# Attention sweep of a graph layer: masks made in pairs, diagonals on GpSimd, two blocks to a take, sides by a table

**Trace summary.** One profiled execution on the slowest core, in us unless ns is written; L12 is line 12 of the kernel. 1 busy time (PEld: TensorE's weight loads), 2 busy tenths in 40 slices (PEclk: granted clock), 3 DMA queues, 4 the chain that ended last, 5 costly groups with the idle time before them and its releaser, 6 DMA issues. The chain is left out here.

```text
span 2426.4 us, 65437 instructions; the slowest of 8 cores (2410.3 to 2426.4 us)
## 1 busy us (share of the span) xinstructions
PE 2167.1 (89%) x28051; PEld 1904.7 (78%) x28051; DVE 2195.8 (90%) x3472; ACT 1840.6 (76%) x2637; POOL 320.8 (13%) x343
## 2 busy tenths in 40 slices
PE   4099999999999999999999999974699999969999
PEld 4099999999999999999999999974466666644455
DVE  5899999999999999999999999976699999976266
ACT  4499999999999999999999999854466666643122
POOL 0000000000000000000000000002377777730000
PEclk8599999999999999999999999995699999989999
DMA  8566776776766767766766666004000000039600
GB/s 228 168 199 186 195 196 191 197 194 190 205 189 197 202 182 203 192 190 188 208 184 194 208 186 197 23 18 141 0 1 1 1 1 1 1 100 312 212 1 9
DMA packets 125708, 345.43 MB, mean 142 GB/s; under 512 B 12949, under 2 KB 39829, under 8 KB 124138
## 3 DMA queue, kind: packets, MB, share of 16 engines
q1 hardware_dynamic: 121818, 339.46, 48.4%
q10 hardware_dynamic: 3600, 1.79, 0.4%
HBM read 336.35 MB, written 4.85 MB: 141 GB/s over the span
## 5 line engine op out<-in xcount | busy, mean ns | idle before, releaser
L671 ACT ACTIVATE att_side<-gat_left,gat_right 128x1024 fp8e4<-128x1024 f32 x1285 | 1352.7, 1137 | 43.9 <-DVE att_sel L765 43.9
L784 PE MATMUL att_ps_v<-gat_vals,att_sel 128*128 128x132 f16 x16384 | 1133.5, 221 | 114.8 <-DVE att_sel L765 109.0
L784 PEld LDWEIGHTS att_ps_v<-gat_vals,att_sel 128*128 128x128 fp8e4 x16384 | 995.3, 97 | 141.1 <-DVE att_sel L765 138.5
L792 PE MATMUL att_ps_v<-gat_vals,gat_mask 128*128 128x132 f16 x8192 | 695.7, 219 | 0.0
L765 DVE TENSOR_TENSOR att_sel<-att_side,gat_mask 128x1024 uint32<-128x1024 uint32 x512 | 624.1, 1219 | 6.4 <-issue 3.3
L749 DVE TENSOR_SCALAR att_side<-gat_left,att_neg_right 128x1024 uint8<-128x1024 f32 x763 | 549.0, 747 | 0.0
L792 PEld LDWEIGHTS att_ps_v<-gat_vals,gat_mask 128*128 128x128 fp8e4 x8192 | 535.7, 96 | 0.0
L134 DVE TENSOR_SCALAR gat_mask<-gat_adjr 128x1024 uint8<-128x1024 f32 x512 | 352.5, 688 | 18.3 <-DMA gat_adjr<-in_adj_w_dram 14.1
L916 POOL MEMSET ssm_ident<- 128x128 f32 x1 | 0.2, 204 | 1631.8 <-POOLq L606 1631.8
L1298 DVE SCALAR_TENSOR_TENSOR scan_cv<-scan_raw,ssm_cw,scan_cv 128x512 f32<-128x512 f32 x144 | 149.2, 1036 | 10.7 <-ACT scan_raw L1216 8.9
L1696 ACT ACTIVATE gnn_th<-gnn_ps_h 128x512 f32<-128x512 f32 (+1 forms) x48 | 28.6, 595 | 96.7 <-PE gnn_ps_h L1901 94.0
(11 more groups left out here) (289 smaller groups left out, 2283.1 us busy)
## 6 DMA issues: line engine op xcount, KB each, us to landing
gat_adjr<-in_adj_w_dram SPq DMA_DIRECT2D x512, 512.0 KB, 4.5
gnn_adjr<-in_adj_own_dram SPq DMA_DIRECT2D x16, 2048.0 KB, 17.3
gat_left<-left_t SPq DMA_DIRECT2D x120, 128.0 KB, 5.4
gat_mask<-in_x_dram SPq DMA_DIRECT2D x4, 1024.0 KB, 13.0
att_d<-att_att SPq DMA_DIRECT2D x8, 512.0 KB, 6.2
rows_xr<-in_x_dram SPq DMA_DIRECT2D x4, 1024.0 KB, 13.3
gnn_w<-in_w_t_dram SPq DMA_DIRECT2D x2, 1364.0 KB
gat_left<-left_t ACTq DMA_DIRECT2D x8, 128.0 KB, 9.0
```

The source lines that it names most:

```text
L671: op = nc.scalar.activation(side[:, step % SIDE_RING, hh, j % ST, :], left[:, run % 2, hh, :], ACT.Sigmoid, bias=right[:, t, h:h + 1], sca ...
L784: nc.tensor.matmul(ps[:, b, hh * HC:(hh + 1) * HC], sel[:, step % SEL_RING, hh, i, b * P:(b + 1) * P].bitcast(F8), vals[:, k * ST + i, pai ...
L792: return nc.tensor.matmul(ps[:, b, 0:COLS].rearrange("p (h x) -> p h x", h=HP)[:, :, HC // 2:HC], masks.place(mask, w * NT + t).squeeze(1) ...
```

**Timings so far.**

| | us |
|---|---|
| median of 3 runs (2421.49 to 2423.44) | 2423.14 |
| the profiled execution: its time / its span on the slowest core (core 5) | 2428.1 / 2426.4 |
| PE busy (share of the span) | 2167.1 (89%) |
| VectorE busy | 2195.8 (90%) |
| ScalarE busy | 1840.6 (76%) |
| GpSimd busy | 320.8 (13%) |

**Task.**

```python
N, H, D = x.shape[0], 4, 32                       # x (8192, 128), adj (8192, 8192)
h = (logmap0(layernorm(x)) @ W.T).reshape(n, H, D)
e_l = einsum('nhd,hd->nh', h, a_l); e_r = einsum('nhd,hd->nh', h, a_r)
logits = leaky_relu(e_l[:, None, :] + e_r[None, :, :], 0.2)
mask = ((adj + eye(n)) > 0)[:, :, None]
attn = softmax(where(mask, logits, -1e30), axis=1)
out = einsum('ijh,jhd->ihd', attn, h).reshape(n, -1) + bias
x = x + expmap0(silu(out))
```

**Change tried.** Masks in the sweep are made two at a time, every second step, from a ring of four adjacency tiles (three before), with 34 made ahead (33 before). The identity is added to the 64 diagonal tiles by GpSimd and no longer by VectorE. ScalarE takes two blocks with one instruction, behind the sides of step 2 instead of step 1. How many of the four sides of a step VectorE does comes from a table for even runs and one for odd runs: per run 43 (even, 45 before) and 45 (odd, 48 before); run 0 and run 15 keep their totals of 48 and 64.

```diff
-ADJ_RING = 3
-MASKS_BEFORE = 33
-MASK_RING = MASKS_BEFORE + 35
+ADJ_RING = 4
+MASKS_BEFORE = 34
+MASK_RING = MASKS_BEFORE + 34
+TAKEN = 2
...
+    def made(tiles):
+
+        return min(tiles, MASKS_BEFORE) + (max(tiles - MASKS_BEFORE, 0) + ST - 1) // ST
...
-            sp.wait_ge(self.mask_ready, T - ADJ_RING + 1)
+            sp.wait_ge(self.mask_ready, self.made(T - ADJ_RING + 1))
...
-        if w * WT <= t < (w + 1) * WT:
-            diag = self.adjr[:, u, (t - w * WT) * P:(t - w * WT + 1) * P]
-            self.nc.vector.tensor_tensor(diag, diag, ident, ALU.add).then_inc(self.diag_done, 1)
-            self.diagonals += 1
-            dve.wait_ge(self.diag_done, self.diagonals)
-        self.nc.vector.tensor_scalar(mask, self.adjr[:, u, :], 0.0, float(MINUS_ONE),
+    def add_diagonal(self, pool, T, ident):
+
+        at = (T % self.NT - T // self.NT * WT) * P
+        self.landed(pool, T)
+        diag = self.adjr[:, T % ADJ_RING, at:at + P]
+        self.nc.gpsimd.tensor_tensor(diag, diag, ident, ALU.add).then_inc(self.diag_done, 1)
+
+    def make(self, dve, T, mask, tiles=1):
+
+        u = T % ADJ_RING
+        for t in range(T, T + tiles):
+            self.landed(dve, t)
+        if self.on_diagonal(T + tiles - 1):
+            dve.wait_ge(self.diag_done, (T + tiles - 1) % self.NT + 1)
+        self.nc.vector.tensor_scalar(mask.rearrange("p t i -> p (t i)"),
+                                     self.adjr[:, u:u + tiles, :].rearrange("p t i -> p (t i)"), 0.0, float(MINUS_ONE),
                                      ALU.is_gt, ALU.mult).then_inc(self.mask_ready, 1)
...
+EVEN_SIDES = (1, 3, 0, 3, 0, 1, 1, 2, 2, 0, 2, 1, 0, 3, 1, 1, 1, 2, 1, 1, 1, 2, 1, 2, 1, 2, 1, 2, 1, 2, 1, 1)
+ODD_SIDES = (2, 2, 0, 3, 0, 2, 3, 0, 0, 2, 2, 1, 0, 3, 2, 0, 1, 3, 1, 2, 1, 1, 1, 1, 1, 2, 3, 0, 2, 1, 2, 1)
 def sides_on_vector(run, k):
 
     if run == RUNS_WITHOUT_MASKS:
-        return 2
-    if run > 0 and k <= TAKE_AT + 2:
-        return (1, 3, 2, 2)[k]
-    if run > 0 and k - 1 in SUM_AT:
-        return 1
-    if run >= PAIRS and run % PAIRS == 0 and k - 1 in ROWS_AT:
-        return 1
-    return 1 + k % 2
+        return (1, 3, 1, 3)[k] if k < 4 else 2
+    if run == 0:
+        return 1 + k % 2
+    return (EVEN_SIDES, ODD_SIDES)[run % PAIRS][k]
...
-TAKE_AT = 1
+TAKE_AT = 2
...
+            @block.gpsimd
+            def _(pool):
+                for T in range(MASKS_BEFORE, masks.total):
+                    if masks.on_diagonal(T):
+                        masks.add_diagonal(pool, T, ident[:, :])
...
-                def take_block(run, t):
-                    act.wait_ge(block_done, run * WT + t + 1)
-                    nc.scalar.activation(sums[:, t, :], ps[:, t, 0:COLS], ACT.Copy).then_inc(taken, 1)
+                def take_blocks(run, t):
+                    act.wait_ge(block_done, run * WT + t + TAKEN)
+                    nc.scalar.activation(sums[:, t:t + TAKEN, :], ps[:, t:t + TAKEN, 0:COLS], ACT.Copy).then_inc(taken, 1)
...
-                    if MASKS_BEFORE + step < masks.total:
-                        masks.make(dve, MASKS_BEFORE + step, masks.place(mask, MASKS_BEFORE + step).squeeze(1), ident[:, :])
+                    T = MASKS_BEFORE + step - ST + 1
+                    if step % ST == ST - 1 and T < masks.total:
+                        masks.make(dve, T, masks.place(mask, T, ST), ST)
...
-                                pe.wait_ge(taken, (run - 1) * WT + b + 1)
+                                pe.wait_ge(taken, ((run - 1) * WT + b) // TAKEN + 1)
```

More of the change, by code:

```diff
@@ L111, in __init__ @@
         self.mask_ready = s.sem("mask_ready")
-        self.diagonals = 0
     @staticmethod
@@ L116, in place, with on_diagonal @@
         return mask[:, T % MASK_RING:T % MASK_RING + tiles, :]
+    @staticmethod
+    def made(tiles):
+        return min(tiles, MASKS_BEFORE) + (max(tiles - MASKS_BEFORE, 0) + ST - 1) // ST
+    def on_diagonal(self, T):
+        return T // self.NT * WT <= T % self.NT < (T // self.NT + 1) * WT
     def load(self, sp, T):
@@ L120, in load, with landed @@
         if T >= ADJ_RING:
-            sp.wait_ge(self.mask_ready, T - ADJ_RING + 1)
+            sp.wait_ge(self.mask_ready, self.made(T - ADJ_RING + 1))
         sp.dma_start(self.adjr[:, u, :], self.adj_w[T // self.NT, :, T % self.NT, :]).then_inc(self.adj_in[u], 16)
-    def make(self, dve, T, mask, ident):
-        w, t, u = T // self.NT, T % self.NT, T % ADJ_RING
-        dve.wait_ge(self.adj_in[u], 16 * (T // ADJ_RING + 1))
-        if w * WT <= t < (w + 1) * WT:
-            diag = self.adjr[:, u, (t - w * WT) * P:(t - w * WT + 1) * P]
-            self.nc.vector.tensor_tensor(diag, diag, ident, ALU.add).then_inc(self.diag_done, 1)
-            self.diagonals += 1
-            dve.wait_ge(self.diag_done, self.diagonals)
-        self.nc.vector.tensor_scalar(mask, self.adjr[:, u, :], 0.0, float(MINUS_ONE),
+    def landed(self, engine, T):
+        engine.wait_ge(self.adj_in[T % ADJ_RING], 16 * (T // ADJ_RING + 1))
+    def add_diagonal(self, pool, T, ident):
[11 more added lines that the diff above has]
+                                     self.adjr[:, u:u + tiles, :].rearrange("p t i -> p (t i)"), 0.0, float(MINUS_ONE),
                                      ALU.is_gt, ALU.mult).then_inc(self.mask_ready, 1)
@@ L269, in _ @@
                     link(nc.gpsimd.memset(ones[:, :], 1.0))
+                    for T in range(MASKS_BEFORE):
+                        if masks.on_diagonal(T):
+                            masks.add_diagonal(pool, T, ident[:, :])
                 @block.scalar
@@ L349, in fill @@
                         for _ in range(count):
-                            masks.make(dve, made, masks.place(mask, made).squeeze(1), ident[:, :])
+                            masks.make(dve, made, masks.place(mask, made))
                             made += 1
@@ L662, in _ @@
                     mine = [j for j in range(HP * ST) if j not in own_sides(run, k)]
-                    takes = list(range(WT)) if run > 0 and k == TAKE_AT else []
+                    takes = list(range(0, WT, TAKEN)) if run > 0 and k == TAKE_AT else []
                     if takes:
@@ L675, in _ @@
                     for t in takes:
-                        take_block(run - 1, t)
+                        take_blocks(run - 1, t)
                     if w > 0 and pair == 0 and k == TANH_AT:
@@ L681, in _ @@
                 may_take(RUNS - 1)
-                for t in range(WT):
-                    take_block(RUNS - 1, t)
+                for t in range(0, WT, TAKEN):
+                    take_blocks(RUNS - 1, t)
                 take_tanh(NW - 1)
@@ L700, in put_together @@
                     if stage == 0:
-                        dve.wait_ge(taken, (run + 1) * WT)
+                        dve.wait_ge(taken, (run + 1) * WT // TAKEN)
                         link(nc.vector.tensor_tensor(all_parts[:, :, :, 0, :], all_parts[:, :, :, 0, :],
@@ L759, in _ @@
                     if pair == 0:
-                        dve.wait_ge(masks.mask_ready, T + ST)
+                        dve.wait_ge(masks.mask_ready, masks.made(T + ST))
                     if step >= SEL_RING:
```

**Effect.** Faster: a run takes 1.0% less time than it did.

The change makes the kernel faster: its ratio to the kernel before is 0.9895, 95% interval 0.9864 to 0.9927, which is 25 us off 2423 us (18 to 33), to about 2398 us. The profiled execution took 2401.07 us.

The account below looks back on a forecast made before the run. VectorE paced the sweep; after the change it, TensorE and ScalarE need 1351, 1345 and 1368 us, so ScalarE bounds it. With 1 to 1.5% coupling, 1420 us becomes about 1387, a gain of 33: 2390 us, between 2372 and 2412.

Parts of the forecast that it names:

- The side: Whole kernel: faster by over 0.2% with chance 0.84, within 0.2% with 0.06, slower with 0.10.
- three reliefs of VectorE: Attention sweep: fewer sides, diagonal adds moved to GpSimd and paired masks cut VectorE from 1412 to about 1351 us.
- 35 sides: Sweep: VectorE makes 728 sides in place of 763, saving 0.72 us each, 25 us; ScalarE gains 37 us.
- masks in pairs: Sweep: 452 masks become 226 pairs, each saving VectorE one fixed part of 0.06 to 0.15 us, some 20 us.
- the next engine's total: Sweep: with VectorE at 1351 us and TensorE at 1345 us, ScalarE's 1368 us becomes the floor.
- The 56 diagonals: Sweep: 56 diagonal adds go from VectorE to GpSimd, saving VectorE 16.0 us.
- The 1412 us: VectorE's busy time, 1412.1 of about 1420 us, from 200 us to the sweep's end near 1620 us.
- ScalarE's saving by taking two blocks at a time: Sweep: double takes save ScalarE perhaps 5 us of its work.
- ScalarE as the new floor: Sweep: ScalarE's sides, takes, tanh and squares grow from 1336 to about 1368 us, the largest engine need.
- coupling: Sweep: rings of three steps and three engines this close lose some 1 to 1.5%, giving about 1387 us.
- The preparation was to stay: Ahead of the sweep: preparation, like everything behind the sweep, was to stay as it is.
- The way to the other side: Run ends: takes behind four ScalarE sides stall about 4 us at each of 15; GpSimd slows VectorE; 2435 us; slower 0.10.

Follow-up runs that it names:

- run 3: Not a follow-up: one of the sweep's 16 runs, each with steps 0 to 31; VectorE's first nine steps, core 2: 29.1 us before, 27.3 us after.

**Why the prediction was right, and where it was not.**

The forecast was 2390 us, a gain of 33 us, within 2372 to 2412 us. The measured gain is 25 us, to about 2398 us. The side and the range held. The reasoning behind them held only in part.

**The main cause.** The sweep lost 23.6 us (1490.1 to 1466.5 us), and nearly all of it comes from two parts of the change acting together: the takes, two blocks at a time and one step later, and the table that says who makes which sides. With these two alone, and masks and diagonals as before, the sweep took 1467.6 us. With the takes alone it took 1488.5 us, with the new masks, diagonals and takes but the old rule for the sides 1487.6 us, and with the new masks, diagonals and table but the old takes 1503.4 us, longer than before.

The shortage is in the first nine steps of a run. There VectorE carries the combination of the last run's sums on top of its steps, and before the change it needed 29.1 us for them back to back (run 3 on core 2, 395.01 to 424.14 us) where TensorE needs 24.9 us. TensorE lost 3.13 us per run in steps 1 to 8. Its selections were then ready only 0.1 to 0.3 us ahead of it, and it lost another 1.90 us in steps 9 to 31. ScalarE at the same time stood still for 35.6 us in 15 waits on core 2, 2.4 us a run, until TensorE had finished a block. With the takes behind step 2 it doesn't stand still any more (0.7 us from 200 to 1570 us), and the table fills the time: in steps 0 to 8, in which the sides of steps 1 to 9 are made, VectorE makes 12 sides in place of 14, and ScalarE's two more sides, 1.04 us each from start to start, are about the 2.4 us. Over 14 runs these two sides are 28 of the 35 that VectorE gave up. VectorE now takes 27.3 us for the nine steps (the two sides are 1.3 us of the difference), and its first selection in them is ready 2.4 to 2.9 us before TensorE starts on it, in place of 1.0 to 1.1 us. TensorE loses 1.33 us in steps 1 to 8 and 0.71 us in steps 9 to 31, but 1.29 us at step 0, in place of 0.03. Two things stay open: the table moved sides in the later steps too, and its two parts were not run apart, and neither were the later place and the double size of the takes.

**The step that failed: a sum of VectorE's work was taken for the path.** The prediction took three reliefs of VectorE, 61 us in all (35 sides 25 us, masks in pairs 20, diagonals 16), and let the sweep fall to the next engine's total. Two of the three, pairs and diagonals, bought next to nothing in the sweep: with them alone it took 1488.5 us, 1.6 us less, though 34 us of work were gone, and without them, takes and table in place, 1467.6 us. Work taken off all over a run hardly helped where the shortage was. With the new masks and diagonals alone TensorE lost 1.45 us per run in steps 9 to 31 in place of 1.90, but 3.60 us in steps 1 to 8 in place of 3.13: a pair lies on one step with 1.135 us where a single mask lay on each with 0.60, and the loss grew at steps 2, 4 and 6 of an even run, behind the pairs (0.19, 0.97 and 0.42 us became 0.84, 1.31 and 0.97). A busy share of 99% over 1420 us said that VectorE was tight, not where. The Trainium skill, Perfetto Trace Analysis, section "Optimization Strategy", says that a kernel can have several regimes, with the most-contended engine changing over time, and that interleaving them may help. The trace agrees: in steps 0 to 8 VectorE had the most work (29.1 us against TensorE's 24.9), and in steps 9 to 31 of an odd run TensorE had (63.7 us against 62.5, an estimate from the spacings of VectorE's instructions). Moving two sides out of the first stretch, with the later takes, did what 34 us less work overall did not.

**The sizes of the terms.** Those of VectorE were near, by the spacing of its instructions, from start to start, where it is back to back. The 35 sides are 0.663 us each, 23.2 us (25 forecast). The 56 diagonals are 0.319 us each, 17.9 us (16.0 forecast). A pair of masks costs 1.135 us and two single ones 2 x 0.602, so 239 pairs save 16.5 us (20 forecast). Together 57.6 us against 61. By durations a pair would save 147 ns (2 x 689 - 1231), twice the 69 ns that it saves, since instructions overlap at their ends. The 1412 us from which they were taken include 7.8 us behind the sweep (from 1620 us on), so VectorE was busy 1404.3 us of the 1420. ScalarE's saving by taking two blocks at a time was set at 5 us and is twice that: the takes' busy time fell from 45.2 to 35.0 us.

**ScalarE as the new floor: not so.** The forecast let it need 1368 us of 1387 and lose 1 to 1.5% to coupling, an allowance without a row behind it. By the same spacing the whole sweep now needs 1420 us of VectorE, 1414 us of ScalarE and 1418 us of TensorE, and takes 1466.5 us. So 3.3% is lost on the largest, 46 us; nearly all of it is in the gaps between TensorE's matmuls, which add up to 50.6 us between its first and its last, on the three cores counted. That the forecast came out within 8 us is partly luck. The sweep was to give 33 us and gave 23.6, and 5.8 us came from the preparation, for which the forecast had nothing.

**The preparation was to stay; it gave 5.8 us.** The first selection came at 121.5 us before and at 115.7 us after, and just as early with the diagonals back on VectorE, so it is not GpSimd that gives it. A ring of four adjacency tiles in place of three is the likely reason: VectorE's waits for adjacency tiles in the first 112 us fell on core 2 from 13.4 us (10.3 and 3.1) to 9.5 us (7.5 and 2.0) in the kernel with the diagonals on VectorE. That is 3.9 of the 5.8 us, and the ring alone was not run.

**The way to the other side.** It was that takes behind four sides would stall TensorE by 4 us at each of 15 ends of a run, and GpSimd hold VectorE up. Both exist and both are small: TensorE loses 1.29 us at step 0 per run (12.4 us in 8 waits for the takes on core 2), nearly all of it in odd runs, and less than the 1.8 us per run won in steps 1 to 8. GpSimd's adds do slow VectorE, and with the adds back on VectorE the time was the same (ratio 0.9903 against 0.9895 for the whole change).

**What to carry to other kernels.**

When three engines are each over 90% busy, don't sum their work: cut the period into its steps, and find in which of them the engine with the most work falls behind. Relief there pays there and in the steps after; 34 us of relief spread over all steps gave 1.6 us here. A wait of an engine that isn't the limit (ScalarE's 35.6 us) is worth removing only together with work to put into it: here the later takes by themselves gave 1.6 us, the table with the old takes made the sweep 13 us longer, and together they gave 22 us. So test such parts in pairs, not only one by one.

**What was not expected of the hardware.**

GpSimd and VectorE hold each other up. GpSimd's add of 128x128 takes 0.90 us in the median on core 2, with single ones of 2.13 us; in the preparation, on all cores, the 20 such adds during which VectorE ran nothing took 0.455 us in the median. GpSimd's spans in a profile are rough, but these are of the same kind. VectorE's own add takes 0.285 us. The two, each in its kernel, core 2, instructions on the adjacency tiles from 120 to 1575 us (duration ns min/median/max):

```profile
L141 POOL TENSOR_TENSOR gat_adjr<-gat_adjr,gat_ident x56: 452/904/2131, 217.9 to 1483.4; 128x128 f32<-128x128 f32 x56
```

```profile
L151 DVE TENSOR_TENSOR gat_adjr<-gat_adjr,gat_ident x56: 283/285/293, 227.2 to 1487.9; 128x128 f32<-128x128 f32 x56
```

And the other way: on all 8 cores of the kernel after, the 301 selections that overlap one of GpSimd's adds take 1.341 us on the mean, the 3795 others 1.221 us, and the 312 sides that do take 0.885 us, the others 0.746 us. At one such place, core 2, three sides take 2.48 us, for which the same engine needs 2.07 us elsewhere:

```profile
218.69 2.48 DVE L775 TENSOR_SCALAR att_side<-gat_left,att_neg_right 128x1024 uint8<-128x1024 f32 x3
```

```profile
217.88 2.08 POOL L141 TENSOR_TENSOR gat_adjr<-gat_adjr,gat_ident 128x128 f32<-128x128 f32 x2 [180.58 <-DMA gat_adjr<-in_adj_w_dram]
```

The Trainium skill, SBUF — State Buffer, section "Who interferes with whom", says that a VectorE instruction with two inputs in SBUF contends with a GpSimd instruction that reads SBUF, as its second input comes through a read interface that the two share. The trace agrees for the selection, which has two such inputs: 0.12 us longer. The side, with one large input, is held up as well, by 0.14 us. Over the 448 adds of the 8 cores these two come to some 0.18 us an add (an estimate from the means above), so over half of the 0.32 us that an add costs VectorE comes back, which fits that moving them changed nothing.

The cores differ more after the change: sweeps of 1490 us lay within about 5 us of each other before, while cores 3 and 5 now take some 3 to 11 us longer than cores 0, 2 and 7. On core 3 VectorE waits 8.8 us for adjacency tiles from 120 to 1575 us, on core 2 3.0 us. Whether tiles fetched in twos are the reason was not tried.
